# A layered attention kernel on eight cores: the keys' stack is read back in two parts, its mask rows only by the first two units

## The edit

Each read of the keys' stack is issued as two transfers, one for each half of 64 partitions. The first unit on each buffer of a group reads 64 partitions in each; every later one reads 48 partitions in each, 16 to 63 of the half, and the mask rows stay in `kS` as they are. The semaphore `k_stacked` counts two transfers in place of one. What is written to `k_scratch`, and the order of the stages, is as it was.

```diff
@@ -695,7 +695,7 @@
-    for name, copies in (("k_kept", 3), ("k_stacked", 1), ("q_kept", 3), ("q_stacked", 2)):
+    for name, copies in (("k_kept", 3), ("k_stacked", 2), ("q_kept", 3), ("q_stacked", 2)):
         n[f"{name}{un.par}"] = 16 * copies
     if un.first_of_layer:
         n.update(w_hi=1 if y.ternary else 4, w_lo=1 if y.ternary else 4)
@@ -928,8 +928,11 @@
                     if before:
 
                         sp.wait_ge(*sg.after("t_psum", before))
-                    sp.dma_start(kS[:, un.par, :, 0:y.KP].bitcast(F32), t["k_scratch"][un.par, :, :, 0:y.KP])\
-                      .then_inc(sg[f"k_stacked{un.par}"], 16)
+                    for b in range(2):
+
+                        rows = slice(64 * b + (16 if before else 0), 64 * b + 64)
+                        sp.dma_start(kS[rows, un.par, :, 0:y.KP].bitcast(F32), t["k_scratch"][un.par, rows, :, 0:y.KP])\
+                          .then_inc(sg[f"k_stacked{un.par}"], 16)
                 elif st == "QR":
```

## The computation

```python
def _attend(q, k, v, causal):
    scale = HD ** (-0.5)
    scores = jnp.einsum('bhqd,bhkd->bhqk', q, k) * scale
    ...
    w = jax.nn.softmax(scores, axis=-1)
    out = jnp.einsum('bhqk,bhkd->bhqd', w, v)
    b, h, s, d = out.shape
    return out.transpose(0, 2, 1, 3).reshape(b, s, h * d)
```

## Baseline

| | before |
|---|---|
| median of 3 runs | 775.37 us (774.33 to 777.71) |
| the profiled execution, its own time | 770.58 us |
| its span on the slowest core (core 5) | 768.6 us |
| spans of the 8 cores | 758.6 to 768.6 us |
| granted TensorE clock, mean of the slowest core | 0.948 |
| TensorE busy (matmuls) | 672.9 us, 88% |
| VectorE busy | 489.6 us, 64% |
| ScalarE busy | 418.1 us, 54% |
| GpSimd busy | 95.6 us, 12% |
| DMA | 90103 packets, 111.48 MB, mean 145 GB/s |
| SyncE's DMA queue, share of 16 engines' span | 48.0% |

### Profiler output for the unedited kernel

The page is one execution under the profiler, slowest core; times in us unless marked ns, Lnnn a source line. Parts: engine busy times, 40 slices in busy tenths (PEclk is TensorE's granted clock), DMA queues, the critical chain, the costliest instruction groups (busy, mean ns, idle before and its releaser), DMA issues. The chain is left out here.

```text
span 768.6 us, 14809 instructions; the slowest of 8 cores (758.6 to 768.6 us)
## 1 busy us (share of the span) xinstructions
PE 672.9 (88%) x5440; PEld 585.1 (76%) x5440; DVE 489.6 (64%) x1267; ACT 418.1 (54%) x856; POOL 95.6 (12%) x141
## 2 busy tenths in 40 slices
PE   0468889888999799999999996879899899899996
PEld 0466778777777688988888896868678887787886
DVE  2537586678777566777787664384665546768653
ACT  1226667453656565555556562354676466557763
POOL 3211200124110100000000001031002112211020
PEclk9999899999999879999999999669999999999999
DMA  7597756778852034333333003875500666858100
GB/s 187 162 259 226 230 167 146 196 185 240 243 192 80 19 133 165 91 115 113 96 118 120 33 1 117 242 232 180 205 2 1 175 139 190 277 180 259 58 1 25
DMA packets 90103, 111.48 MB, mean 145 GB/s; under 512 B 65528, under 2 KB 82288, under 8 KB 84464
## 3 DMA queue, kind: packets, MB, share of 16 engines
q1 hardware_dynamic: 89072, 108.77, 48.0%
q10 hardware_dynamic: 960, 1.77, 0.9%
HBM read 80.34 MB, written 30.95 MB: 145 GB/s over the span
## 5 line engine op out<-in xcount | busy, mean ns | idle before, releaser
L1450 PE MATMUL psum<-kS,qS 128*112 128x376 f32 (+1 forms) x384 | 113.2, 368 | 17.3 <-DMA kS<-k_scratch 3.8
L1476 PE MATMUL psum<-qS,kS 128*125 128x224 f32 (+1 forms) x448 | 92.2, 310 | 10.3 <-ACT qS L1095 3.1
L1476 PEld LDWEIGHTS psum<-qS,kS 128*125 128x125 f32 (+1 forms) x448 | 72.9, 198 | 24.3 <-ACT L0P L1082 5.8
L1450 PEld LDWEIGHTS psum<-kS,qS 128*112 128x112 f32 x384 | 60.4, 187 | 38.4 <-DVE L2mx L1220 12.0
L1220 DVE TENSOR_REDUCE L2mx<-psum 112x1 f32<-112x375 f32 x128 | 66.1, 544 | 35.2 <-PE psum L1450 33.3
L1082 ACT ACTIVATE L2P<-psum 125x448 f32<-125x448 f32 (+1 forms) x112 | 57.0, 544 | 27.9 <-PE psum L1476 22.5
L1082 ACT ACTIVATE L0P<-psum 125x448 f32<-125x448 f32 (+1 forms) x112 | 58.3, 544 | 25.4 <-PE psum L1482 15.9
L1644 ACT ACTIVATE MOEhH<-MOEhf 128x448 fp32r<-128x448 f32 x72 | 41.1, 573 | 52.8 <-PE psum L199 51.0
L1770 DVE TENSOR_TENSOR MOEhL<-MOEhf,MOEhH 128x448 fp32r<-128x448 f32 x72 | 44.3, 620 | 31.5 <-ACT MOEhH L1644 30.5
L1216 DVE CUSTOM_DVE_ANT_0 L0junk<-psum,L0mb 112x112 f32<-112x112 f32 (+1 forms) x128 | 47.1, 407 | 15.4 <-PE psum L1450 14.7
L1635 ACT ACTIVATE MOEhf<-psum 128x448 f32<-128x448 f32 x72 | 38.2, 542 | 20.3 <-PE psum L199 15.7
(11 more groups left out here) (309 smaller groups left out, 1871.0 us busy)
## 6 DMA issues: line engine op xcount, KB each, us to landing
kS<-k_scratch SPq DMA_DIRECT2D x16, 1504.0 KB, 8.1
qS<-q_scratch SPq DMA_DIRECT2D x48, 224.0 KB, 5.4
w1f<-ffn_w_dram SPq DMA_DIRECT2D x9, 1024.0 KB, 9.2
w2f<-ffn_w_dram SPq DMA_DIRECT2D x9, 1024.0 KB, 6.3
k_scratch<-w2Hodd SPq DMA_DIRECT2D x24, 376.0 KB, 3.7
k_scratch<-w2Lodd SPq DMA_DIRECT2D x24, 376.0 KB, 4.4
attn_w<-attn_w_dram SPq DMA_DIRECT2D x5, 1024.0 KB, 7.0
ctx<-ctxT_dram SPq DMA_DIRECT2D x12, 375.0 KB
```

The source lines that it names most:

```text
L1450: ins = pe.matmul(PS[0:S, 2 + k % 2, n * y.KP:(n + 1) * y.KP], qS[:, un.par, h // 2, h % 2, :], kS[:, un.par, h // 2, 0:y.KP], start=n == ...
L1476: ins = pe.matmul(PS[0:y.KS, k % 2, 2 * S * n:2 * S * (n + 1)], kS[:, un.par, j, kt * y.KS:(kt + 1) * y.KS], qS[:, un.par, j, :, :], start ...
```

## Timing with the edit

Change in run time: +2.7%.

The changed kernel took 795.78 us (median of 4 runs, 792.91 to 801.9) against 776.54 us for the kernel before in the same comparison. The ratio is 1.0272 with a 95% interval of 1.0229 to 1.0314: slower by 2.7%, where 773.9 us was predicted, with an upper bound of 777.5 us.

What follows compares the result with a forecast made beforehand. The prediction took TensorE to bound the kernel, its matmuls filling 672.9 us of a 768.6 us span. Queries' waits, earlier released work and the first unit's second issue gave 775.4 - 1.5 - 0.5 + 0.5 = 773.9 us, range 770 to 777.5 us.

Steps and rivals of the forecast that it cites:

- A quarter fewer bytes saves about 2 us of the DMA engines' time for each read: Keys' reads, attention layers: 22 of 24 lose a quarter of their bytes, about 2 us of DMA time where the queue is full.
- The queries' read shares the engines with a smaller transfer and can land sooner; about half of the 3.0 us of waits on these reads goes: Queries' reads queued with the keys' reads: likeliest case, about half of TensorE's 3.0 us of waits goes, 1.5 us.
- At most the 3.0 us of waits on the queries' reads can go: TensorE's six waits on queries' reads, attention layers: 3.0 us in all, taken as the most that could go.
- The first unit's wait on the keys' read stays or grows by 0.5 us: First unit, between 40 and 60 us, still reading all rows: its 3.8 us wait stays or grows 0.5 us by a second issue.
- 24 more issues at about 0.5 us each; some 8 of them on the chain would cost 4 us: SyncE's queue: each second issue delays queries' reads and writes behind it by 0.5 us; some 8 on the chain, 4 us.
- the way to a slower kernel: Keys' reads over 48 partitions land no sooner, second issues delay SyncE's queue: 779.5 us; slower by over 0.5%, chance 0.08.

## Review

### Why the prediction was wrong

The main cause of the measured slowdown is the split of one read over 128 partitions into two that each lie in one half of the partitions. With this split alone, all mask rows still read, the kernel took 804.72 us, 3.6% above the kernel before; with the same two transfers of 64 partitions made of the even and of the odd ones, it took 777.44 us, 0.2% above it and within the uncertainty. A whole read of a crossed layer's keys, from its first issue to its last landing, took 8.2 us in one transfer, 10.7 us in two halves and 8.2 us as even and odd partitions (medians over all cores). With the halves TensorE waited longer on the queries' reads, which stand in the same queue, and its granted clock was lower.

The Trainium skill, page "SBUF — State Buffer", section "Door 1: The DMA port swizzle", has a rule on ports: partitions 0 to 63 reach only 8 of the 16, and 64 to 127 the other 8. By that rule the halves are slow and the even and odd partitions are not, and the runs agree (a 752 KB half landed after 9.0 us, 752 KB of every second partition after 6.4 us), though no trace names a port. The same page says in "Can I just issue two DMAs to hit both halves?" that the only way to hit all ports is one transfer over all 128 partitions; here packets of transfers of 64 partitions that lie in both halves took 592 ns, against 580 ns in one transfer over all 128 and 880 ns in the halves, and the measurement decides.

Step by step:

- **A quarter fewer bytes saves about 2 us of the DMA engines' time for each read.** Wrong, and the step that failed. Time was taken from bytes, with the rate of a transfer of another shape. Packets of the same 12,032 B took 1,030 ns in place of 580 ns, their total on the 16 engines went from 76.5 to 111.2 us, and a whole read took 10.2 us in place of 8.2 us. The count was off too, though little hangs on it: 20 of the 24 reads lose a quarter of their bytes, not 22, since four units are the first on their buffer, two in each group of layers.
- **The queries' read shares the engines with a smaller transfer and can land sooner; about half of the 3.0 us of waits on these reads goes.** Where TensorE waited, the reverse happened: the halves held the engines longer, the waits on the queries' reads rose from 3.0 to 11.1 us on the slowest core (2.9 to 10.6 us on the mean core), and the chain of waits passes through two of them of over 10 us where it had one.
- **At most the 3.0 us of waits on the queries' reads can go.** A bound on a gain, and no bound on a loss. Some of these reads already ended just past their deadline (six waits of at most 1.1 us each on the slowest core), and when late ones got later the waits grew in number and in length, to seven with one of 3.5 us.
- **The first unit's wait on the keys' read stays or grows by 0.5 us.** Too small: the waits on the keys' reads went from 1.7 to 4.0 us on the mean core. The first unit reads all rows, now in two halves, and its read, from the first issue to the last landing, took 11.6 us in place of 8.9 us (medians of the eight cores).
- **24 more issues at about 0.5 us each; some 8 of them on the chain would cost 4 us.** This was the price put on the way to a slower kernel, 779.5 us (775.4 and 4 are 779.4). The issues cost nothing measurable: two transfers over all partitions took 779.19 us, a ratio of 1.0038 (0.9993 to 1.0083). That interval does not exclude the 4 us, but it excludes that issues explain the loss. The same sentence of the prediction did name reads that move their bytes no faster, but took the worst for an equal time, not for a longer one.
- **Not in the prediction: the clock.** TensorE's busy time rose from 673.4 to 680.2 us on the mean core with the same instructions, and the granted clock, averaged over the cores, fell from 0.946 to 0.936. From 180 to 240 us it was 1.00 before and 0.94 after, a mean of stretches at 2.4 GHz and others at 1.2 GHz. This part of the loss belongs to the halves too: with all rows in two halves the clock was 0.927 and TensorE busy for 682.7 us, with even and odd partitions 0.946 and 674.4 us. Why the clock fell is not shown. More idle time of TensorE around its waits is a guess, and from 480 to 530 us TensorE was busy for less while the clock was higher, 0.76 against 0.69.
- **The gain that was meant.** Even in one transfer over both halves, leaving out 16 of the 128 rows brought nothing (778.84 us, ratio 1.0021), since the read landed no sooner, 8.3 us against 8.1 us. Inside the two halves it cannot be told: with all rows the kernel was slower (ratio 1.0361, 1.0281 to 1.044) than without the mask rows (1.0272, 1.0229 to 1.0314), but the intervals overlap. Leaving out all 32 in a transfer that lies in both halves was not tried.

### What to carry to other kernels

Before a transfer to SBUF is cut into parts, look at which partitions each part holds, and keep both halves of the partitions in each. Cut along the free dimension (779.19 us) or into even and odd partitions (777.44 us), the same read cost nothing measurable; cut into halves it cost 3.6%. Short waits on a transfer do not tell what a slower one costs: here 3.0 us of waits on the slowest core stood against a loss of 19 us, much of it through other reads in the same queue.

Don't price a transfer by its bytes with the rate of another shape; look for one of the new shape in the trace, or expect that its rate is unknown.

The queries' stack is read by two transfers, each into one half of the partitions, in the kernel before and in every version of it. It has shorter rows than the crossed layers' keys, and whether it would gain from another cut was not tried.

### What the runs showed of the hardware that was not expected

- 48 partitions of a half take nearly as long as all 64: 564 KB landed in 9.1 us and 752 KB in 9.0 us on the slowest core, and over all cores of the changed kernel a whole read took 10.2 us with 48 partitions in each half and 10.8 us with 64, for a quarter fewer bytes. Packets took 1,030 ns in the changed kernel and 880 ns with all rows. In the same way 112 partitions landed in 8.3 us against 8.1 us for 128, with packets of 685 ns against 580 ns. By the port table of the Trainium skill, page "SBUF — State Buffer", section "Door 1: The DMA port swizzle", partitions 16 to 63 still put eight partitions on four of their ports, as 0 to 63 do on all eight, so the most loaded port has no less to do. The landing times come near to that; no run isolated it.
- A block of 64 partitions across the middle, 32 to 95, has packets as fast as the even partitions, though it is contiguous: in reads that begin with it the first 64 packets took 648 ns on average, against 661 ns with the even partitions and 885 ns with a half.
- A transfer twice as large, over all partitions, landed sooner (1504 KB in 8.1 us) than a half of it in one half of the partitions (752 KB in 9.0 us). Part of that half's time is spent beside or behind the other half: over all cores the first of two full halves landed after 7.2 us and the second after 10.1 us.
- The halves cost much where the rows are long and little where they are short. A self-attention layer's keys are read in pieces of 448 B. With all rows, a whole read of these 448 KB took 4.8 us in one transfer, 5.2 us in two halves and 4.8 us as even and odd partitions; a crossed layer's 1504 KB, in pieces of 12,032 B, took 8.2, 10.7 and 8.2 us (medians over all cores).
